# Repeated products of keys in two waits of TensorE, last image of a convolution, attention and expert block

### What does this kernel compute?

```python
x = x + L0_conv(_gn(x), ...)           # x: 4 images of 32 x 32 pixels, 64 channels, f32
t = _to_tokens(x)                      # 4 x 1024 tokens x 64

n = _ln_t(t)                           # attention, no weights: keys = queries = values = n
attn = softmax(einsum('bnd,bmd->bnm', n, n), axis=-1)
t = t + einsum('bnm,bmd->bnd', attn, n)

n = _ln_t(t)                           # 8 experts, the best 2 for each token
probs = softmax(n @ router_w + router_b, axis=-1)
top_p, top_i = top_k(probs, 2)
top_p = top_p / sum(top_p, axis=-1, keepdims=True)
expert_out = einsum('bnd,edc->bnec', n, expert_w) + expert_b
t = t + einsum('bnk,bnkc->bnc', top_p, gathered(expert_out, top_i))
```

### Which lines change?

TensorE's program gets a helper that multiplies the first 128 columns of `keys_hl` with its first 512, in turn into either bank of `pA`. It is called in the last image alone: 22 products behind `attended_tokens` and 14 behind `logits`. Nothing waits for these products, they wait for nothing, and nobody reads what they write.

```diff
@@ -788,6 +788,10 @@
                 last.then_inc(s["moe_made"], 1)
+
+            def keep_clock(times):
+                for i in range(times):
+                    pe.matmul(pA[:, half(i % 2)], keys_hl[:, 0:P], keys_hl[:, 0:HALF], start=True, stop=True)
 
             front_pairs(0)
@@ -881,8 +885,10 @@
             attended_tokens(B - 1)
+            keep_clock(22)
             router_rows(B - 1)
             logits(B - 1)
+            keep_clock(14)
             gate_columns(B - 1)
             for j in range(4):
                 turned(B - 1, j)
```

### What did one profiled run look like?

The page is one execution under the profiler, slowest core; times in us unless marked ns, Lnnn a source line. Parts: engine busy times, 40 slices in busy tenths (PEclk is TensorE's granted clock), DMA queues, the critical chain, the costliest instruction groups (busy, mean ns, idle before and its releaser), DMA issues.

```text
span 326.1 us, 3610 instructions
## 1 busy us (share of the span) xinstructions
PE 273.9 (84%) x1055; PEld 124.1 (38%) x1055; DVE 238.8 (73%) x506; ACT 182.9 (56%) x318; POOL 16.0 (5%) x18
## 2 busy tenths in 40 slices
PE   4798998698759999898899798989997878892586
PEld 3544443243233234346332363543235245221554
DVE  7554899931557999699999977999999667206371
ACT  1728955942397384676838448855482165661142
POOL 7000300000200000002000000200000000000000
PEclk9999999979979999799999969999998599998569
DMA  6100000000000000000000000000000000000000
GB/s 191 29 0 3 0 0 0 1 0 0 0 1 2 0 0 3 0 0 3 33 0 0 0 0 0 0 0 32 0 2 1 0 2 0 32 1 0 2 0 32
DMA packets 4344, 3.02 MB, mean 9 GB/s; under 512 B 2277, under 2 KB 3433, under 8 KB 4329
## 3 DMA queue, kind: packets, MB, share of 16 engines
q1 hardware_dynamic: 4328, 2.84, 3.0%
HBM read 1.79 MB, written 1.05 MB: 9 GB/s over the span
## 4 chain that ended last, share of the span: by engine, by line
PE 39%; DVE 37%; ACT 11%; issue 11%; DVEq 1%; ACTq 0%; POOL 0%; POOLq 0%
PE pC L577 7%; PE pA L530 5%; PE pB L530 4%; PE pC L721 3%; PE pD L756 3%; PE pD L530 3%; DVE ln_p L1103 3%; PE pC L585 3%; PE pC L746 2%; DVE hs L1024 2%; DVE hs L1034 2%; DVE hs L1035 2%; DVE ln_mv L1107 2%; PE pD L711 1%; DVE ln_x L1110 1%
## 5 line engine op out<-in xcount | busy, mean ns | idle before, releaser
L414 ACT ACTIVATE probs<-pD 128x512 f32<-128x512 f32 x64 | 37.6, 593 | 30.9 <-PE pD L712 30.6
L721 PE MATMUL pC<-probs,v 128*64 128x512 f32 x128 | 34.5, 616 | 1.3 <-ACT probs L414 1.0
L711 PE MATMUL pD<-keys_hl 128*128 128x512 f16 x64 | 24.6, 384 | 2.8 <-DVE keys_hl L1128 2.4
L712 PE MATMUL pD<-keys_lh,keys_hl 128*128 128x512 f16 x64 | 24.3, 379 | 0.0
L1180 DVE TENSOR_TENSOR xpad<-xpad,gate 128x512 f32<-128x512 f32 x32 | 20.2, 687 | 3.9 <-PE pD L756 3.7
L577 PE MATMUL pC<-xpad,wconv_pair 128*128 128x512 f32 x48 | 21.8, 603 | 0.1
L756 PE MATMUL pD<-ident,xpad 128*128 128x128 f32 x128 | 19.1, 298 | 2.4 <-issue 2.1
L437 ACT ACTIVATE probs<-pD 128x512 f32<-128x512 f32 x32 | 17.5, 593 | 5.1 <-PE pD L756 5.0
L756 PEld LDWEIGHTS pD<-ident,xpad 128*128 128x128 f32 x128 | 15.3, 152 | 13.0 <-issue 12.2
L278 POOL TENSOR_TENSOR bcp_t<-hs 16x1024 f32<-16x1024 f32 x4 | 10.0, 2506 | 195.7 <-DVE x L1072 165.1
L711 PEld LDWEIGHTS pD<-keys_hl 128*128 128x128 f16 x64 | 6.2, 97 | 30.8 <-ACT probs L414 18.0
(11 more groups left out here) (212 smaller groups left out, 554.9 us busy)
## 6 DMA issues: line engine op xcount, KB each, us to landing
x_tok<-in_x_dram SPq DMA_DIRECT2D x4, 256.0 KB, 3.3
out_dram<-x SPq DMA_DIRECT2D x3, 256.0 KB, 2.0
out_dram<-x SPq DMA_DIRECT2D x2, 128.0 KB, 1.7
hs<-in_L_conv_conv_w_dram SPq DMA_DIRECT2D x2, 96.0 KB
hs<-in_L_conv_conv_w_dram SPq DMA_DIRECT2D x1, 192.0 KB
w_in<-in_L_conv_w_in_dram SPq DMA_DIRECT2D x2, 64.0 KB
expert<-in_L_ffn_expert_w_dram SPq DMA_DIRECT2D x2, 64.0 KB
bias_blk<-in_L_ffn_expert_b_dram SPq DMA_DIRECT2D x8, 2.0 KB
```

The source lines that it names most:

```text
L414: act.activation(probs[:, m, half(hh)], pD[:, half(u % 2)], ACT.Exp, scale=KEY_SCALE ** -2, accum_out=o_s[:, m, hh:hh + 1]).then_inc(s["pr ...
L711: pe.matmul(bank, own, keys_hl[:, half(hh)], start=True, stop=False)
L712: pe.matmul(bank, own, keys_lh[:, half(hh)], start=False, stop=True).then_inc(s["sc_made"], 1)
L721: last = pe.matmul(pC[hh * C:hh * C + C, 0:HALF], v1[:, m, 0:C], probs[:, m, half(hh)], start=m == 0, stop=m == J - 1)
```

### How fast was the old version?

| what | value |
| --- | --- |
| time, median of 3 runs (lowest to highest) | 326.85 us (326.53 to 329.39) |
| the profiled execution: its own time / its span | 327.84 us / 326.1 us |
| busy: TensorE / VectorE / ScalarE / GpSimd | 84% / 73% / 56% / 5% |
| chain that ended last: TensorE / VectorE / ScalarE / issue | 39% / 37% / 11% / 11% |
| granted TensorE clock, mean of the span | 0.932 |
| granted clock, 296 to 298 us / 298 to 299 us / 299 to 315 us | 1.00 / 0.95 / 0.50 |
| granted clock, 315 to 316.5 us / 316.5 us to the end | 0.68 / 1.00 |
| granted clock in the third image, 252 to 261 us | 0.50 |
| logits of the third image (16 products, from 249.70 us) | 2.31 us |
| gated token products of VectorE, last image, seven slots | 4.47 us |
| bias product of the third image, two matmuls (from 265.08 us) | 1.12 us |

### What was expected?

The prediction took the last image to be bound by a chain of waits through TensorE, idling twice for VectorE and slowed by half clock. Savings of 2.2, 1.2 and 0.5 us sum to 3.9, giving 323.2 us, range 322.3 to 325.4.

### Faster or slower?

Faster: a run takes 1.2% less time than it did.

With the two groups of products the kernel took 324.53 us (median of 20 executions, 321.46 to 327.13); the kernel before 327.38 us (20 executions, 326.53 to 332.21). The ratio is 0.9875, 95% interval 0.9837 to 0.9913: faster by 1.25%. The ratio leaves disturbed executions out and the medians do not; the medians differ by 2.85 us, the means of all 20 executions (328.45 and 324.47 us) by 3.99 us. The profiled execution took 325.97 us with a span of 324.1 us and a mean granted clock of 0.942.

A forecast was written before the change was run, and what follows sets the result against it.

The forecast's parts named there:

- The products fit into the waits: In the last image 22 products (4.8 us) and 14 (3.1 us) fit TensorE's two waits, by 0.6 and 0.8 us.
- Router transposes and logits: Last image, first router transpose to last logit: 5.4 us falls to 3.2 us at full clock, 2.2 us saved.
- The gated tokens' transposes: Last image: sixteen transposes (3.76 us) go at VectorE's pace, 0.64 us a slot, ending some 1.2 us earlier against the gate.
- the bias product: Last image, on TensorE: falls from 1.67 to about 1.1 us, 0.5 us saved.
- The sum: Last image: savings of 2.2, 1.2 and 0.5 us, 3.9 us in all.
- The weaker case: Last image: clock falls near 304 us, the 14 products overrun by about 1 us, some 3 us remain saved.
- The products that do not hold the clock: Last image: products at 0.44 us each overrun waits by 4.2 and 2.3 us; about 333 us; chance of slower 0.05.

### Why the prediction held, and where it was off

The main cause of the gain: TensorE's granted clock stays at 1.00 (2.4 GHz) through the last image, where before it was 0.50 (1.2 GHz) from 299 to 315 us. With the products the part of the last image from the transposes of the attention's output to VectorE's last sum took 25.10 us for 28.98 us, 3.88 us less, or 1.19% of the span of 326.1 us; the ratio of the two kernels is 0.9875, 1.25% faster. Eight traces show that the products do it: with both groups that part took 25.10, 25.14, 25.10 and 25.10 us (the changed kernel twice, and two kernels with further products in the third image; the last of the four had half clock for some 3 us in the second wait); with the first group alone 26.48 us; with the second alone 28.46 us; without either 28.98 us in the kernel before, and 30.57 us in a kernel with products in the third image alone, where the last image has the same code.

Point by point, as the prediction put it:

- **The products fit into the waits, by 0.6 and 0.8 us, and delay nothing.** TensorE idled 0.71 and 0.79 us behind them. Right.
- **Router transposes and logits, 5.4 us, fall to 3.2 us: 2.2 us saved.** From the first transpose to VectorE's first step on the logits it was 301.11 to 306.54 us before, 302.92 to 306.18 us after: 5.43 and 3.26, 2.17 us saved, as forecast.
- **The gated tokens' transposes end 1.2 us earlier against the gate, with VectorE then setting the pace; the bias product saves 0.5.** From VectorE's first gated token to the chain's entry into the bias product it was 310.31 to 314.91 us before, 309.95 to 313.38 us after: 4.60 and 3.43, 1.17 us saved. The size came out, but the pace-setter did not: behind VectorE's first slot (0.70 us) the chain of waits led through four transposes (0.64 us), ScalarE's copy of their result (0.61 us) and eight transposes (1.23 us). That VectorE's pace (eight slots in 4.90 us) would have given nearly the same, some 313.2 us for 313.38 by an estimate from these rows, is luck. The bias product fell from 1.67 to 1.12 us.
- **The sum is 3.9 us.** 3.88 us measured in that part, between one trace before and one after. That it is so close is luck in part: against the 30.57 us of the other trace without the products it would be 5.47 us.
- **The weaker case: the clock falls behind the logits, the 14 products overrun by about 1 us, 3 us remain.** One run showed it, in a kernel with further products in the third image: the 14 products took 4.88 us for 3.20, and the gates' transpose began 0.9 us late. The overrun came as forecast, and the loss was mis-sized: the part still took 25.10 us, so nothing was lost. VectorE went on making gated tokens meanwhile, and the transposes caught up: from the gates' transpose to the bias product 2.52 us, where it is 3.25 us without the overrun.
- **The products that do not hold the clock would overrun.** Only with the first group left out did this occur: the 14 products took 6.10 us, the gates' transpose was 2.1 us late (forecast was 2.3 us, though 14 products of 0.44 us in a wait of 3.92 make 2.2), and even then the kernel was not slower (ratio 0.9992, 0.9958 to 1.0025), since the clock was back behind them.
- **323.2 us predicted, 324.53 us measured.** The step that was off is the last one, from the sum to a time: the sum of the last image was taken from the median of three executions (326.85 us; less 3.9 that is 322.95, and the other 0.25 us has no term) as if the rest of the kernel were the same each time. It is not, so it is luck in part that the median fell into the range. The 20 executions of the changed kernel ran from 321.46 to 327.13 us, a spread wider than the gain; the medians of the two kernels differ by 2.85 us and the means by 3.99 us, and in a second job the changed kernel's median was 321.52 us. In two traces of the changed kernel itself the last image's part began at 296.83 and 295.12 us. The difference is in the third image: in the one, TensorE was at half clock a second time, from 264 to 270 us, and its bias product took 2.07 us for 1.12.

What that second stretch of half clock costs can be read from five traces of kernels without products in the third image. From the transposes of the attention's output in the third image to those in the last it was 56.87 and 56.85 us with it, and 54.61, 54.59 and 54.58 us without: 2.3 us. The kernel before was traced without it and the changed kernel first with it, so their spans (326.1 and 324.1 us) differ by 2.0 us only; the changed kernel's second trace, without it, had a span of 322.4 us, 3.7 us less than before.

What stays open is much of the spread of the executions. The granted clock goes with it in part: of the 20 executions of the changed kernel, the nine with spans of 324.1 to 325.3 us had mean clocks of 0.937 to 0.947, the eleven of 319.4 to 322.6 us had 0.952 to 0.963. Whether the second stretch is what parts these two groups is not shown, as only one of the 20 was traced. Within the shorter group something else is at work: 319.6 us came with 0.952 and 322.4 us with 0.958. With products in three waits of the third image four executions still lay between 318.32 and 323.37 us; the one traced (319.48 us) had a granted clock of 1.00 in that image from 247 us on, and the two longest had lower means than it, 0.947 and 0.952 for 0.962. A last store that landed in 2.7 us for 1.7 was seen once. Executions of the changed kernel with spans of 319.5 us, 2.9 us below the shorter of its two traced ones, left no trace, and what they do not have was not found.

Either group alone gave less than both: the part took 26.48 us with the first and 28.46 us with the second, for 25.10 us. Whether both together give more than the sum of the two is not shown: against the 28.98 us of the kernel before they saved 2.50 and 0.52 us alone and 3.88 together, against the 30.57 us of the other trace without products 4.09 and 2.11 alone and 5.47 together. The second group behind a first wait that was left empty ran at half clock, 0.43 us for each product, and the clock came back only at 312.2 us, with its last products.

The Trainium skill, page "TensorE: Matmul & The Clock Gate", section "Part 1: The HAM clock gate (the "warmup" mystery)", says that the chip lowers the clock of an idle TensorE and that the moment of the change shifts from run to run, since the chip's watch does not start with the kernel. The traces agree: without the products the last image's code was at half clock up to 316 us in one execution and up to 319 us in another, and took 28.98 and 30.57 us. The table in the section "Why this matters for your kernels" of the Trainium skill's same page advises against idle gaps of TensorE between bursts of matmuls. Here, idle gaps of 5.46 and 3.92 us became 0.71 and 0.79 us, and the clock stayed at 1.00 in three of the four traces with both groups; in the fourth it was at half for some 3 us.

### What carries over to other kernels?

Where TensorE waits on another engine's chain near the end of a kernel and its later steps lie on the chain that ends last, look at the granted clock of the steps behind the wait; products into a free bank that nobody waits for can keep it up, and here, where they ended before the wait did, they cost nothing. Fill each long wait in turn: here the first group alone, in one trace of each, took 2 us more off the last image than the second alone, whose products ran at the low clock. Judge such a change by the length of the stretch that it touches, in several traces, since the executions of one kernel spread by more than the gain, and one stretch of half clock elsewhere moved the start of the last image's part by 2.3 us.

### What did the runs show of the hardware that was not expected?

Half clock can follow short waits as well: in the third image TensorE idled 1.31 and 0.24 us around eight transposes, and the clock fell near 251 us, to stay at 0.50 until 261 us although f32 products filled most of that time. Six products in the 1.3 us wait and four in the next (1.1 us) kept it up there, and it fell instead behind the next wait, of 2.0 us. Nor do products guarantee the clock: in the kernel with products in three waits of the third image it fell near 300.6 us in the last image, among the 14 products, while TensorE was busy without a gap (4.00 of the 4.00 us from 300 us on), and was back near 304 us. The return is late too: without the first group TensorE began to work again near 300 us, at half clock, and the clock rose at 312 us with the 14 products from 306 us on, at 316 us without them, and at 319 us in another execution without them.
